# Two edge stages of a graph kernel on one core: the second stage's round reordered, index searches spread over the first stage, bias added in one product

## The diff under test

- Stage two's round has another order. TensorE before: turn(n-2), outp(n-2), product(n), sums(n+1), gram(n-1), edges(n), look_up. After: sums(n), turn(n-1), gram(n-2), look_up, product(n), edges(n), outp(n-1). VectorE and ScalarE follow: the layer norm of group n is done in round n, and rows are scattered two rounds behind instead of three.
- The edge means are one VectorE instruction a group instead of four on ScalarE. ScalarE makes the copies for the moments from the result, and the moments take one product a tile instead of two, with a column of ones behind the row.
- Eleven searches instead of six lie in stage one, one for every four groups, spread over its loop.
- The bias is one bf16 product for all four tiles (24 rows by 512 columns) instead of a product of 6 rows behind each tile's, in both stages. The degrees are stored for that with six stores instead of two, and loaded with one DMA a group instead of two.

```diff
+            def store_degrees(eng, k):
+
+                eng.dma_start(deg_s[:, k, :].rearrange("g (h n) -> g h n", h=2), deg_parts[:, k % 2, :]
+                              ).then_inc(deg_kept, 16)
...
+                    for rest, rows in zip(b_all, (b1_rows, b2_rows)):
                         for k in range(3):
-                            step(dve.tensor_copy(parts[:, k, :], row[:, :]))
-                            last = dve.tensor_tensor(row[:, :], row[:, :], parts[:, k, :], ALU.subtract)
-                            step(last)
+                            step(dve.tensor_copy(b_part[:, :], rest[:, :]))
+                            if k == 0:
+                                step(dve.tensor_scalar(b_own[:, :], b_part[:, :], part_is[:, 0:1], None, ALU.mult))
+                            else:
+                                step(dve.scalar_tensor_tensor(b_own[:, :], b_part[:, :], part_is[:, k:k + 1],
+                                                              b_own[:, :], ALU.mult, ALU.add))
+                            if k < 2:
+                                step(dve.tensor_tensor(rest[:, :], rest[:, :], b_part[:, :], ALU.subtract))
+                        for j in range(TG):
...
+        def load_degrees(sp, degr, more_in, n, b):
+
+            sp.dma_start(degr[b][:, :], deg_s[bass.ds(n, 1), :, :].rearrange("o d (j n) -> (o d j) n", n=P)
+                         ).then_inc(more_in[b], 16)
...
         SEARCH = 5
-        LEAD = 6
+        LOOPS_A = GROUPS // NB - 1
+        LEAD = LOOPS_A
+        assert LEAD % NB == NB - 1
...
+        def searched(n, b, f):
+
+            if isinstance(n, int) and n < LEAD:
+                return n, 0, n + 1, n
+            before = LEAD // NB + (0 if b == LEAD % NB else 1)
+            used = (f - before) + (LEAD if b == 0 else 0)
+            return n, b, used, max(n - NB + 1, LEAD) if isinstance(n, int) else n - NB + 1
...
                         staged(GROUPS, sums, t, 1)
                         product(*t)
-                        if early(t[0]):
-                            look_up(pe, *early(t[0]))
+                        if early(t, 2):
+                            look_up(pe, *early(t, 2))
...
                     def body(t):
+                        if early(t, 3):
+                            signs(act, *early(t, 3))
                         staged(GROUPS, indices, t, NB + 1)
                         staged(GROUPS, root, t, -1)
                         staged(GROUPS, norm, t, -1)
                         staged(GROUPS, relu, t, -2)
-                        if early(t[0]):
-                            compare(act, *early(t[0]))
-                            signs(act, *early(t[0]))
+                        if early(t, 1):
+                            compare(act, *early(t, 1))
 
...
                     def product(n, b, f):
 
                         pe.wait_ge(aT_done, n + 1)
-                        pe.wait_ge(more_in[b], 64 * f + (16 if is_last(n) else 0))
+                        pe.wait_ge(more_in[b], 48 * f + (16 if is_last(n) else 0))
                         wait(pe, v_done, n)
+                        pe.matmul(psZ[:, :], degr[b][:, :], b2_rows[:, :, :].rearrange("k t d -> k (t d)"),
+                                  start=True, stop=False)
                         for j in range(TG):
-                            o = psZ[:, j * D:(j + 1) * D]
-                            pe.matmul(o, aT[b][:, j * P:(j + 1) * P], w2[:, :], start=True, stop=False)
-                            last = pe.matmul(o, degr[b][:, j * P:(j + 1) * P], b2_rows[:, :], start=False,
-                                             stop=True)
+                            last = pe.matmul(psZ[:, j * D:(j + 1) * D], aT[b][:, j * P:(j + 1) * P], w2[:, :],
+                                             start=False, stop=(j == TG - 1))
                         last.then_inc(z_done, 1)
 
                     def edges(n, b, f):
 
                         pe.wait_ge(eT_done, n + 1)
                         wait(pe, ye_e, n)
+                        wait(pe, gram_added, n - 1)
                         for j in range(TG):
                             last = pe.transpose(psT[:, j * DE:(j + 1) * DE], eT[b][:, j * P:(j + 1) * P], ident[0:DE, 0:DE])
                         last.then_inc(et_done, 1)
 
                     def gram(n, b, f):
 
-                        pe.wait_ge(ye_e, n + 1)
+                        pe.wait_ge(ye_e, n + 1 if is_last(n) else n + 2)
+                        pe.wait_ge(em_done, n + 1)
                         wait(pe, gram_added, n)
                         at = TG * DE
                         for j in range(TG):
-                            pe.matmul(psT[0:DE, at:at + DE], em[b][:, j, :], ye[b][:, j, D:YW],
-                                      start=(j == 0), stop=(j == TG - 1))
-                        for j in range(TG):
-                            last = pe.matmul(psT[0:DE, at + DE:at + DE + 1], em[b][:, j, :], ones[:, :],
+                            last = pe.matmul(psT[0:DE, at:at + DE + 1], em[b][:, j, :], ye[b][:, j, D:YW + 1],
                                              start=(j == 0), stop=(j == TG - 1))
                         last.then_inc(gram_done, 1)
 
...
                         last.then_inc(y_done, 1)
 
                     def body(t):
-                        staged(GROUPS, turn, t, -2)
-                        staged(GROUPS, outp, t, -2)
+                        sums(*t)
+                        staged(GROUPS, turn, t, -1)
+                        staged(GROUPS, gram, t, -2)
+                        staged(GROUPS, lambda *m: look_up(pe, *searched(*m)), t, LEAD)
                         product(*t)
-                        staged(GROUPS, sums, t, 1)
-                        staged(GROUPS, gram, t, -1)
                         edges(*t)
-                        staged(GROUPS, lambda *m: look_up(pe, *m), t, LEAD)
-                    sums(*unit(0))
-                    pipeline(pe, GROUPS, body, peel=2)
+                        staged(GROUPS, outp, t, -1)
+                    pe.wait_ge(primed, 1)
+                    pipeline(pe, GROUPS, body, peel=3)
+                    turn(*unit(GROUPS - 1))
+                    gram(*unit(GROUPS - 2))
+                    outp(*unit(GROUPS - 1))
                     gram(*unit(GROUPS - 1))
-                    for n in range(GROUPS - 2, GROUPS):
-                        turn(*unit(n))
-                        outp(*unit(n))
 
...
-                    def edge_mean(n, b, f):
-                        wait(act, put[b], 64 * (f - 1))
-                        act.wait_ge(et_done, n + 1)
+                    def last_means(n, b, f):
+                        act.wait_ge(ye_e, n + 1)
                         wait(act, gram_done, n - NB + 1)
                         for j in range(TG):
-                            act.activation(em[b][:, j, :], psT[:, j * DE:(j + 1) * DE], ACT.Copy,
-                                           scale=rdeg_last[:, bass.ds(n * TG + j, 1)])
-                            last = act.activation(ye[b][:, j, D:YW], psT[:, j * DE:(j + 1) * DE], ACT.Copy,
-                                                  scale=rdeg[:, bass.ds(n * TG + j, 1)])
-                        last.then_inc(ye_e, 1)
+                            last = act.activation(em[b][:, j, :], ye[b][:, j, D:YW], ACT.Copy,
+                                                  scale=last_here[:, bass.ds(n * TG + j, 1)])
+                        last.then_inc(em_done, 1)
 
                     def root(n, b, f):
                         act.wait_ge(small, 3 * (n + 1))
                         act.activation(var[b][:, :], var[b][:, :], ACT.Sqrt).then_inc(std_done, 1)
 
                     def body(t):
-                        staged(GROUPS, relu, t, -2)
-                        staged(GROUPS, edge_mean, t, -1)
-                        staged(GROUPS, root, t, -1)
-                        staged(GROUPS, norm, t, -1)
-                        staged(GROUPS, get_indices, t, NB)
+                        staged(GROUPS, get_indices, t, NB - 1)
                         staged(GROUPS, put_indices, t, -1)
-                        staged(GROUPS, lambda *m: compare(act, *m), t, LEAD + 1)
-                        staged(GROUPS, lambda *m: signs(act, *m), t, LEAD)
+                        staged(GROUPS, lambda *m: compare(act, *searched(*m)), t, LEAD + 1)
+                        staged(GROUPS, relu, t, -1)
+                        staged(GROUPS, lambda *m: signs(act, *searched(*m)), t, LEAD)
+                        last_means(*t)
+                        root(*t)
+                        norm(*t)
 
...
+                    def rows_e(n, b, f):
+
+                        dve.wait_ge(et_done, n + 1)
+                        wait(dve, put[b], 64 * (f - 1))
+                        wait(dve, gram_done, n - NB + 1)
+                        dve.tensor_tensor(ye[b][:, :, D:YW], psT[:, 0:TG * DE].rearrange("p (t c) -> p t c", c=DE),
```

(140 more changed lines are left out.)

66 lines of the change are left out of this document (28 added, 38 removed).

## The computation

```python
x1 = relu(layer_norm(mean_by_dst((x @ W1 + b1)[src])) * g1 + be1)
x2 = relu(layer_norm(x1 + mean_by_dst((x1 @ W2 + b2)[src])) * g2 + be2)
h0 = layer_norm(x + (x2 @ Wo + bo + x))
e_aggr = mean_by_dst(edge_attr)              # 96 edge features
h = relu(batch_norm(concat([h0, e_aggr, u]) @ V1 + c1))
out = layer_norm(h0 + h @ V2 + c2)
```

## The kernel as it stood

| | before |
|---|---|
| median of 3 runs | 1690.41 us |
| profiled execution: its time / its span | 1676.21 us / 1674.1 us |
| TensorE / VectorE / ScalarE / GpSimd busy | 1395.7 / 1266.5 / 1114.2 / 704.2 us |
| stage two: GpSimd's first gather to its last scatter, about | 334 to 874 us |
| 90 to 270 us (stage one): TensorE, GpSimd busy; granted clock; DMA share | 155.6, 137.9 us; 1.00; 0.88 |
| 550 to 800 us (stage two): the same | 206.7, 178.7 us; 0.81; 0.43 |
| VectorE, rows plus bias (L1142), one | 0.69 us |
| ScalarE, edge means (L1067 and L1069, 8 a round), one | 0.38 and 0.39 us |

### One profiled run, no edit

The page is one execution under the profiler, slowest core; times in us unless marked ns, Lnnn a source line. Parts: engine busy times, 40 slices in busy tenths (PEclk is TensorE's granted clock), DMA queues, the critical chain, the costliest instruction groups (busy, mean ns, idle before and its releaser), DMA issues. The chain is left out here.

```text
span 1674.1 us, 37733 instructions
## 1 busy us (share of the span) xinstructions
PE 1395.7 (83%) x9169; PEld 1230.2 (73%) x9169; DVE 1266.5 (76%) x4825; ACT 1114.2 (67%) x3112; POOL 704.2 (42%) x687
## 2 busy tenths in 40 slices
PE   1788887668888788888846888869999999999998
PEld 0555565457766676677745766759999999999998
DVE  4677776546567756757738999939999999999997
ACT  0344443646666756757637999917888888888887
POOL 2777776067677767767750000002222222222221
PEclk9999999997889958969967999969999999999999
DMA  2788888254444434434319999734444444444441
GB/s 63 251 286 306 300 300 287 63 142 127 123 130 131 131 102 128 135 119 130 109 51 380 345 348 348 263 128 172 175 177 177 176 176 176 176 176 176 176 177 60
DMA packets 185176, 309.58 MB, mean 185 GB/s; under 512 B 48236, under 2 KB 116708, under 8 KB 182162
## 3 DMA queue, kind: packets, MB, share of 16 engines
q1 hardware_dynamic: 150508, 239.02, 41.8%
q0 software_dynamic: 21952, 43.39, 8.7%
q10 hardware_dynamic: 12666, 26.61, 4.1%
HBM read 207.79 MB, written 106.16 MB: 188 GB/s over the span
## 5 line engine op out<-in xcount | busy, mean ns | idle before, releaser
L1492 POOL TENSOR_TENSOR hb_d<-F_d,c_bc 128x640 f32<-128x640 f32 (+1 forms) x79 | 121.4, 1537 | 664.4 <-DVE F_d L1606 664.4
L507 POOL DMA_INDIRECT xg_b<-x_by_slot,idx_b x196 | 187.7, 958 | 134.1 <-ACT idx_b L499 67.4
L507 POOL DMA_INDIRECT xg_a<-in_x,idx_a x196 | 195.5, 997 | 72.5 <-issue 56.1
L519 POOL DMA_INDIRECT y_e_by_node<-ye_b,pidx_b x196 | 195.5, 997 | 65.9 <-issue 63.8
L1552 ACT ACTIVATE aH_d<-psH_d,bn_shift,bn_scale 128x320 f32<-128x320 f32 x314 | 182.4, 614 | 60.9 <-ACT o_d L1575 36.8
L1336 PE MATMUL psG<-H_c 128*128 128x225 f32 (+1 forms) x782 | 171.2, 366 | 57.3 <-ACT H_c L1307 57.3
L1336 PEld LDWEIGHTS psG<-H_c 128*128 128x128 f32 (+1 forms) x782 | 143.9, 192 | 84.6 <-ACT H_c L1307 55.2
L1534 PE MATMUL psO_d<-v,aH_d 128*128 128x128 f32 x1564 | 193.7, 279 | 1.1 <-ACT aH_d L1552 1.1
L1534 PEld LDWEIGHTS psO_d<-v,aH_d 128*128 128x128 f32 x1564 | 189.0, 191 | 1.6 <-issue 1.2
L1575 ACT ACTIVATE o_d<-v_d,nmr_d,r_d 128x128 f32<-128x128 f32 x391 | 159.3, 482 | 40.9 <-DVE nmr_d L1648 40.9
L1307 ACT ACTIVATE H_c<-H_c,h_s,h_r 128x128 f32<-128x128 f32 x391 | 158.5, 481 | 0.0
(11 more groups left out here) (221 smaller groups left out, 3879.3 us busy)
## 6 DMA issues: line engine op xcount, KB each, us to landing
y_e_by_node<-fill_ye SPq DMA_DIRECT2D x23, 1904.0 KB
F_c<-y_e_by_node SPq DMA_DIRECT2D x78, 560.0 KB, 4.9
F_d<-y_e_by_node SPq DMA_DIRECT2D x78, 560.0 KB, 4.0
xb_c<-in_x SPq DMA_DIRECT2D x78, 320.0 KB, 3.7
xb_d<-in_x SPq DMA_DIRECT2D x78, 320.0 KB, 2.8
out<-o_d ACTq DMA_DIRECT2D x78, 320.0 KB, 2.2
x_by_slot<-x_a SPq DMA_DIRECT2D x49, 256.0 KB, 5.6
x1r_b<-x_by_slot SPq DMA_DIRECT2D x49, 256.0 KB
```

Source lines behind the costliest of these rows:

```text
L507: pool.indirect_dma_start(rows[b][:, j, :], None, table, bass.IndirectOffsetOnAxis(ap=idx[b][:, j:j + 1], axis=0)).then_inc(gat[b], 16)
L519: pool.indirect_dma_start(table, bass.IndirectOffsetOnAxis(ap=idx[b][:, j:j + 1], axis=0), rows[b][:, j, :], None, bounds_check=top, oob_i ...
L1492: pool.tensor_tensor(hb[b][0:pr, 0:rr, :], F[b][0:pr, 0:rr, 0:D], bc(c2_bc[0:pr, :], pr, rr), ALU.add).then_inc(hb_done, 1)
```

## Measured

Slower: a run takes 3.6% more time than it did.

| | before | after |
|---|---|---|
| median | 1694.41 us (1680.52 to 1701.57, 4 runs) | 1749.99 us (1748.08 to 1752.81, 4 runs) |
| ratio to before | | 1.0355, 95% interval 1.0308 to 1.0401 |
| profiled execution: its time / its span | 1676.21 / 1674.1 us | 1749.08 / 1747.4 us |
| GpSimd's first gather of stage two | 334.2 us | 305.9 us |
| first gather to start of the last scatter, stage two | 537.2 us | 640.1 us |

The kernel became slower by 56 us in the medians and by 73 us between the two profiled executions, because the profiled one of before lay 18 us under its median. The second difference lies in two places: stage two begins 28.4 us earlier and takes 102.9 us more, and what follows is the same to 1.3 us.

A forecast was written before the change was run, and what follows sets the result against it. The prediction took GpSimd's eight indirect DMA issues a round, near 10.25 us, as stage two's bound. Its terms, -25 us junction, -5 end, +10 loop and +12 clock, led to 1682 us, range 1640 to 1730.

The forecast's parts named there:

- The junction of the stages: Between stage one and stage two: GpSimd's idle time from 289 us to 334 us shrinks with spread searches, gaining 20 to 25 us.
- Stage two is bound by GpSimd's issues: Stage two: eight issues a round set a floor near 10.25 us; cheaper products and fewer ScalarE passes win at most half a microsecond.
- The new order makes a loop through one round: Stage two: turn, moments, search, product, residual, norm take 11.1 us at full clock, 14.3 at half; counted as +10 us.
- the eleven rounds without a search: Stage two: 11 of 49 rounds have no search and were put at GpSimd's floor, 10.25 us each.
- A tenth of the rounds at half clock adds 12 us: Stage two: TensorE's clock is halved in a tenth of the rounds, which then take 14.3 us; counted as +12 us.
- the 11 of the sum: Stage two: the 11 us a round assumed at full clock for the 38 rounds with a search.
- The strongest way to slower: Stage two: TensorE rests some 4 us a round, half the rounds run at half clock, 1735 us; slower overall had 0.30.
- Rows stored a round earlier give 5 us at the end: Last rounds of stage two: rows are stored a round earlier, which gains 5 us.

## Afterwards

### Why the prediction was wrong

The forecast was 1682 us, a small gain; measured were 1750 us, 3.6% slower. **The main cause is a loop through one round of stage two, which the new order closes, and in which nearly all of TensorE's work runs at half clock while it rests 3.8 us in each round**: from the turn to the product TensorE needs 6.7 us, from residual to norm VectorE and ScalarE need 6.6 us, the next turn waits for that norm, and a round takes 13.5 us where GpSimd's eight indirect DMAs take 10.3. With turn, output product and what hangs on them put one round later, and nothing else, the kernel took 1623.6 us. With the rest in front of the turn filled by 24 useless transposes it took 1626.2 us, with the clock at 0.98 instead of 0.63 in the stage and TensorE's part of the loop 3.7 us instead of 6.7. Either remedy alone takes the whole loss away, so it took both: with the loop at full clock, and without the loop at a clock of 0.82, a round took 10.4 and 10.3 us. The 24 transposes put inside the loop instead, with a rest of 4.6 us left, made it 1846.7 us.

Point by point:

- *The junction of the stages gives 20 to 25 us, from hiding the searches in stage one.* Right: GpSimd's idle time there fell from 45.1 to 19.8 us. Its first gather of stage two moved from 334.2 to 305.9 us, and lay within 2 us of that in all five variants, which all have the spread searches. The other 3 us were gained before the junction.
- *Stage two is bound by GpSimd's issues, so cheaper products and fewer ScalarE passes can win at most half a microsecond a round.* Right about the bound, for a round without the loop. With the whole round of before put back, and the one-product bias and the spread searches kept, stage two took 507.7 us instead of 537.2, 0.6 us a round. ScalarE's passes and the products for the moments were those of before in that run, so what won was the cheaper bias, the five searches fewer, or both; they were not parted. In the new order the loop was the limit.
- *The new order makes a loop through one round.* Right, and named for the right parts. Its sizes, 11.1 us at full clock and 14.3 at half, were 0.7 and 0.8 too long: measured were 10.4 with the rest filled and 13.5 in the changed kernel. (3.6 us doubled and 7.5 make 14.7, not 14.3.) VectorE's and ScalarE's part was put at 7.5 us, hand-overs included, and took 6.6. That the eleven rounds without a search run at GpSimd's pace was right too: in the changed kernel the last of them took 10.3 to 10.5 us each, loop and all.
- *A tenth of the rounds at half clock adds 12 us.* **This step failed.** No row gave the tenth. The kernel before already had a clock of 0.81 to 0.83 in this stage, which between the levels 0.50 and 1.00 is more than a third of the time at half, and between 350 and 800 us 17 of its 42 products ran wholly at half clock. The forecast also counted a rest of some 4 us in every new round, where the old order had one of 2 us at most, and let it weigh only in the slower case below. In the changed kernel the clock was 0.63, three quarters of the time at half; all 34 turns and 32 of 34 products between 350 and 800 us had the half clock. With the loop's size as measured, 38 searched rounds at 13.4 us instead of the 11 of the sum are 91 us, more than the whole miss of 68.
- *The strongest way to slower: the low clock holds for half of the rounds, 1735 us.* The right mechanism, but as a tail case, and for half of the rounds where it was nearly all. The rest and the low clock are not independent: at half clock the loop is 3 us longer, and a rest of 3.8 us remains in it, because VectorE's and ScalarE's part, during which it lies, takes 6.6 us at the low clock and 6.5 at the full one.
- *Rows stored a round earlier give 5 us at the end.* Not seen: from the last scatter on, both kernels take the same time to 1.3 us, and the last rounds are inside the lengthened stage. It was not tested by itself.

### What to carry to other kernels

Before you move a part nearer to its source, follow the chain from the part through all engines back to itself one round later, and compare its length with the present limit, with TensorE's share counted at half clock whenever the new order leaves TensorE idle for several microseconds in each round, or the trace shows half clock in that stage already. A loop of that kind is opened by taking a result one round later, which here cost no instruction; the result has to stay in its buffer a round longer. And read the granted clock over the instructions that matter: a mean of 0.63 here hid a loop whose TensorE part ran almost wholly at 0.50, and one of 0.84 went with the slowest kernel of all.

### What the runs showed of the hardware

- Work of no use made the changed kernel 124 us (7%) faster, 1626.2 us instead of 1750.0. In the changed kernel the clock rose while TensorE was about to stop and was high for the first half of its rest.
- The length of the rest does not decide the clock by itself. With the rest filled to 1.97 us the clock stayed at 1.00 in nearly all rounds, and with 3.8 or 4.6 us of rest it fell within the rest or right after it. But in the kernel before, a rest of 2.0 us at most in each round went with a clock of 0.83. It even had long stretches at half clock in which TensorE was hardly idle. In the 29 us of this window it was busy for 25.87, and what set the clock there stays open:

```profile
592.00:621.00 29.00, 25.87 (x135) 22.26 (x134) 13.64 (x50) 14.04 (x53) 16.74 (x18) 0.50 0.36 100
```

- Stage one shows that a low clock can cost nothing. Its bias product is cheaper too, TensorE's busy time from 90 to 270 us fell from 155.6 to 116.8 us, and the granted clock fell from 1.00 to 0.66. GpSimd still made 141 instructions instead of 139 in that time, so GpSimd's pace did not change. The window of the changed kernel:

```profile
90.00:270.00 180.00, 116.81 (x597) 88.80 (x596) 149.41 (x543) 104.21 (x326) 137.34 (x141) 0.66 0.92 315
```

- That the emptier TensorE is what lowered the clock in stage one was not tested by an experiment; all five variants have the cheaper product there, and all have a clock of 0.59 to 0.68 from 90 to 270 us.
